# First cross-attention of a six-part model: score banks in two pairs, one shared bank, scores seven pairs ahead, keys and values in three buffers

## The diff under test

The scores alternate between banks 0, 1 and 2, 3, so that the scores of a pair wait for the maximum of the pair before the last; they run seven slots ahead. The transposed scores move to banks 4 and 5, the weighed values to 6, and all other uses share bank 7. Keys and values each have three buffers and semaphores of their own; the values move to a tensor of their own and the projection's weights into the freed space. The sums are now turned first (tokens on partitions), the reciprocal is taken of 112 x 16 numbers, and that is spread. GpSimd's 14 lag units lie 0, 5, 5, 4 ahead of the four norm roots instead of 4, 4, 4, 2.

```diff
-        PAIRS, AHEAD = B * 8, 5
+        PAIRS, AHEAD = B * 8, 7
 ...
-            for b in range(B):
-                if b >= 2:
-                    sp.wait_ge(st_ready, 8 * (b - 1))
-                ...  # keys of b into k_s[b % 2]
-                if b >= 2:
-                    sp.wait_ge(av_done, 4 * (b - 1))
-                ...  # values of b into v_t[b % 2]
+            for b in range(3):
+                load_keys(b)
+            sp.dma_start(wo4[:, :, :], dr["wo4"]).then_inc(wo_loaded, 16)
+            sp.wait_ge(y_copied, len(UNITS))
+            for b in range(3):
+                load_values(b)
+            moe_load(sp)
+            for b in range(3, B):
+                sp.wait_ge(st_ready, 8 * (b - 2))
+                load_keys(b)
+                sp.wait_ge(av_done, 4 * (b - 2))
+                load_values(b)
 ...
         def slot_uses(n):
-            if at % 2 and 0 <= n + 1 < PAIRS:
-                uses.append(("max", (n + 1) // 2))
+            if at % 2 and 0 <= n + 3 < PAIRS:
+                uses.append(("max", (n + 3) // 2))
+            if at == 0 and -1 <= b < B - QB - 1:
+                uses.append(("q", b + 5))
 ...
+            if at == 2 and 1 <= b <= B:
+                uses.append(("rs", b - 1))
+            if at == 4 and 1 <= b <= B:
                 uses.append(("sum", b - 1))
-            if at == 3 and 1 <= b <= B:
+            if at == 6 and 1 <= b <= B:
                 uses.append(("wo", b - 1))
 ...
         def xat_bank(kind, i):
-            return ps[5 + XAT_AT[(kind, i)] % 3]
+            return ps[4 + i] if kind == "q" and i < 4 else ps[7]
 ...
-                    if n >= 1:
-                        pe.wait_ge(max_done, n)
+                    if n >= 2:
+                        pe.wait_ge(max_done, n - 1)
-                ins = pe.matmul(ps[a][0:T, 0:S2], q_s[h, m, b * T:(b + 1) * T], k_s[h, b % 2, m, :],
+                ins = pe.matmul(ps[2 * (n % 2) + a][0:T, 0:S2], q_s[h, m, b * T:(b + 1) * T], k_s[h, b % 3, m, :],
 ...
+            def turn_sums(b):
+                bank = xat_claim(pe, "rs", b)
+                pe.wait_ge(ot_copied, b + 1)
+                for m in range(4):
+                    last = pe.matmul(bank[0:T, 4 * m:4 * m + 4], o_t[:, m * T:(m + 1) * T], ident[:, 16:P:32],
+                                     start=True, stop=True)
+                last.then_inc(rs_ready, 1)
+
             def spread_sums(b):
                 bank = xat_claim(pe, "sum", b)
-                pe.wait_ge(ot_copied, b + 1)
-                for r in range(4):
-                    last = pe.matmul(bank[32 * r:32 * r + 32, 0:4 * T],
-                                     ident[:, 32 * r + 16:32 * r + 17].to_broadcast([P, 32]), o_t[:, :],
-                                     start=True, stop=True)
+                pe.wait_ge(rs_done, RS_0 + b + 1)
+                for m in range(4):
+                    for r in range(4):
+                        last = pe.matmul(bank[32 * r:32 * r + 32, m * T:(m + 1) * T],
+                                         rs_s[:, 4 * m + r:4 * m + r + 1].to_broadcast([T, 32]),
+                                         ident[0:T, 0:T], start=True, stop=True)
 ...
-                        link(dve.reciprocal(o_n[:, :], xat_bank("sum", i)[:, 0:4 * T]))
-                        dve.tensor_tensor(o_n[:, :], o_t[:, :], o_n[:, :], ALU.mult).then_inc(divided, 1)
+                        dve.tensor_tensor(o_n[:, :], o_t[:, :], xat_bank("sum", i)[:, 0:4 * T], ALU.mult)\
+                            .then_inc(divided, 1)
 ...
-                for unit in range(4 * q, min(4 * q + 4, KC * KHIGH)):
+                for unit in range((0, 0, 5, 10)[q], (0, 5, 10, KC * KHIGH)[q]):
                     kernel_lags(pool, link, unit)
```

More of the change, by code:

```diff
@@ L86, in build @@
         q_s = sb("q_s", [P, 4, TOK], pool=xat)
-        wo4 = sb("wo4", [P, 4, D], pool=xat)
+        v_t = sb("v_t", [JR, 3, JC, 4 * P], pool=xat)
+        rs_s = sb("rs_s", [T, 16], pool=xat)
         e_t = sb("e_t", [P, 4, 2, JC * T], pool=xat)
         xd_end = XD[:, :, :].rearrange("p k n -> p (k n)")[:, 2048:2 * TOK]
-        nm_w = xd_end[:, 0:2 * P].rearrange("p (z n) -> p z n", z=2)
-        o_t = xd_end[:, 256:256 + 4 * T]
-        o_n = xd_end[:, 704:704 + 4 * T]
+        nm_w = xd_end[:, 0:4 * P].rearrange("p (z n) -> p z n", z=4)
+        o_t = xd_end[:, 512:512 + 4 * T]
+        o_n = xd_end[:, 960:960 + 4 * T]
         bq_s = sb("bq_s", [P, 4], pool=xat)
-        k_s = enc_w0[:, 0:8 * S2].rearrange("p (z m n) -> p z m n", z=2, m=4)
-        v_t = enc_w0[:, 8 * S2:8 * S2 + 3072].rearrange("p (z j n) -> p z j n", z=2, j=JC)
+        k_s = enc_w0[:, 0:12 * S2].rearrange("p (z m n) -> p z m n", z=3, m=4)
+        wo4 = enc_w0[:, 12 * S2:12 * S2 + 4 * D].rearrange("p (k n) -> p k n", k=4)
         kg = sb("kg", [P, 12, KC, NS], pool=xat)
@@ L740, in add_bias_rows @@
                 pool.wait_ge(norm_done, norm_value)
-                pool.wait_ge(xt_ready, norm_value)
+                pool.wait_ge(xt_ready, norm_value - 1 + KC)
             for q in range(NQ):
@@ L786, in build @@
             sem("kg_arg"), sem("kg_trig"), sem("kg_done"), sem("k_stored"))
-        PAIRS, AHEAD = B * 8, 5
-        kv_loaded, KV_0 = [z_ready, z_abs], len(UNITS)
+        PAIRS, AHEAD = B * 8, 7
+        k_loaded, K_0 = [z_ready, z_abs, bc_ready], (len(UNITS), len(UNITS), NQ)
+        v_loaded, V_0 = [bc_copied, bc_split, u_done], (NQ, NQ, len(UNITS))
+        rs_ready, rs_done, RS_0 = dA_ready, scan_done, 2 * len(UNITS)
         q_ready, q_copied = sem("q_ready"), sem("q_copied")
@@ L800, in xat_load, with load_keys, load_values @@
                 sp.dma_start(k_s[32 * r + 16:32 * r + 32, :, :, :].rearrange("p z m n -> p (z m n)"),
-                             dr["ones"][0].partition_broadcast(16))\
-                    .then_inc(wo_loaded, 16)
-            for b in range(B):
-                if b >= 2:
-                    sp.wait_ge(st_ready, 8 * (b - 1))
+                             dr["ones"][0].partition_broadcast(16)).then_inc(wo_loaded, 16)
+            def load_keys(b):
                 heads = dr["k_all"][b].rearrange("(m r d) n -> r d m n", m=4, r=4)
                 for r in range(4):
-                    sp.dma_start(k_s[32 * r:32 * r + 16, b % 2, :, :], heads[r]).then_inc(kv_loaded[b % 2], 16)
-                if b >= 2:
-                    sp.wait_ge(av_done, 4 * (b - 1))
[L811 to L817, removed]
+                    sp.dma_start(k_s[32 * r:32 * r + 16, b % 3, :, :], heads[r]).then_inc(k_loaded[b % 3], 16)
+            def load_values(b):
+                sp.dma_start(v_t[0:JR, b % 3, :, :].rearrange("p j n -> p (j n)"), dr["v_all"][b])\
+                    .then_inc(v_loaded[b % 3], 16)
+            for b in range(3):
[10 more added lines that the diff above has]
+                load_values(b)
             kernel_store(sp)
@@ L823, in slot_uses @@
             uses = []
-            if at % 2 and 0 <= n + 1 < PAIRS:
-                uses.append(("max", (n + 1) // 2))
[L826 to L831, removed]
+            if at % 2 and 0 <= n + 3 < PAIRS:
+                uses.append(("max", (n + 3) // 2))
+            if at == 0 and -1 <= b < B - QB - 1:
+                uses.append(("q", b + 5))
+            if n in (2, 4):
+                uses.append(("x1", n // 2 - 1))
+            if at == 2 and 1 <= b <= B:
+                uses.append(("rs", b - 1))
+            if at == 4 and 1 <= b <= B:
                 uses.append(("sum", b - 1))
-            if at == 3 and 1 <= b <= B:
+            if at == 6 and 1 <= b <= B:
                 uses.append(("wo", b - 1))
-            if at == 6 and b >= QB and b % QB == 0:
-                uses += [("xt", 2 * (b // QB) - 2), ("xt", 2 * (b // QB) - 1)]
+            if at in (2, 4) and b > QB and b % QB == 2:
+                uses.append(("xt", 2 * (b // QB) - 2 + (at == 4)))
+            if at == 6 and b == B:
+                uses += [("xt", 2 * NQ - 2), ("xt", 2 * NQ - 1)]
             return uses
@@ L841, in build @@
         XAT_AT = {u: i for i, u in enumerate(XAT_USES)}
-        XAT_FREED = {"q": (q_copied, 0), "max": (max_added, 0),
+        XAT_FREED = {"q": (q_copied, 0), "max": (max_added, 0), "rs": (rs_done, RS_0),
                      "sum": (divided, 0), "wo": (wo_added, 0), "xt": (xf_ready, 8), "x1": (xf_ready, 6)}
         def xat_bank(kind, i):
-            return ps[5 + XAT_AT[(kind, i)] % 3]
+            return ps[4 + i] if kind == "q" and i < 4 else ps[7]
         def xat_claim(pe, kind, i):
@@ L853, in xat_claim @@
                 pe.wait_ge(proj_added, B)
-            if n >= 3:
-                before, j = XAT_USES[n - 3]
+            if n >= 4:
+                before, j = XAT_USES[n - 1]
                 freed, base = XAT_FREED[before]
                 pe.wait_ge(freed, base + j + 1)
-            return ps[5 + n % 3]
+            return xat_bank(kind, i)
         def xat_pe(pe):
@@ L877, in score @@
```

(64 more changed lines are left out.)

## The computation

```python
q = (x @ Wq.T + bq).reshape(B, NQ, 16, 16)
k = (context @ Wk.T + bk).reshape(B, NKV, 16, 16)
v = (context @ Wv.T + bv).reshape(B, NKV, 16, 16)
attn = softmax(einsum('bihd,bjhd->bhij', q, k) / 4, axis=-1)
out = einsum('bhij,bjhd->bihd', attn, v).reshape(B, NQ, 256)
x = layernorm(x + out @ Wo.T + bo)
# before it: a selective scan; after it: top-2 of 8 experts, a 4-layer encoder,
# a second cross-attention with a long convolution, a gated mixer
```

## Baseline

| | |
|---|---|
| median of 3 executions | 2744.46 us (2738.45 to 2745.64) |
| profiled execution: own time, span | 2742.51 us, 2740.6 us |
| PE, PEld, DVE, ACT, POOL busy in the span | 79%, 55%, 59%, 27%, 33% |
| scores (L884): first, last start | 371.8, 785.8 us |
| value weighing of two pairs (L915), at the faster clock | 0.78 us |
| output projection of one batch row (L934) | 3.68 us at 588.08, 1.95 us at 788.99 |
| reciprocal of the spread sums (L1059), DVE | 2.96 us, one per batch row |
| PE and PEld before scores (L884), waiting for the DMA of values, 350 to 800 us | 51.6 + 41.7 us, 25 times |
| granted clock, 588 to 615 us | 0.82 |

### Profiler output for the unedited kernel

One profiled execution on the slowest core, in us unless ns is written; L12 is line 12 of the kernel. 1 busy time (PEld: TensorE's weight loads), 2 busy tenths in 40 slices (PEclk: granted clock), 3 DMA queues, 4 the chain that ended last, 5 costly groups with the idle time before them and its releaser, 6 DMA issues.

```text
span 2740.6 us, 36682 instructions
## 1 busy us (share of the span) xinstructions
PE 2173.6 (79%) x14852; PEld 1517.0 (55%) x14852; DVE 1608.5 (59%) x3034; ACT 734.0 (27%) x1387; POOL 894.8 (33%) x715
## 2 busy tenths in 40 slices
PE   7787777577669997899999999987666786767776
PEld 2333345455546665787888888776454553434532
DVE  7888835355542332455555565566399996455245
ACT  6545232223221122222222222222222221111122
POOL 7886349916300002343534434332200002110000
PEclk9888878788778998899999999998767657888987
DMA  4212233111110001000100100100331010400000
GB/s 135 80 47 85 76 61 105 35 52 46 41 38 30 1 1 73 1 1 1 60 1 1 60 1 1 45 1 1 90 68 34 26 30 24 95 0 0 1 0 27
DMA packets 63592, 101.22 MB, mean 37 GB/s; under 512 B 32361, under 2 KB 56930, under 8 KB 62210
## 3 DMA queue, kind: packets, MB, share of 16 engines
q1 hardware_dynamic: 63426, 98.90, 12.5%
HBM read 78.39 MB, written 20.50 MB: 36 GB/s over the span
## 4 chain that ended last, share of the span: by engine, by line
PE 58%; DVE 23%; POOL 7%; DMA 4%; ACT 4%; issue 3%; SPq 0%; POOLq 0%; DVEq 0%; ACTq 0%
PE PS L1422 8%; PE PS L1438 7%; PE PS L1178 4%; DVE st_h L682 4%; DVE top L2176 3%; PE PS L1157 3%; DVE w_s L2185 3%; PE PS L1339 3%; DMA enc_w<-v_all_scratch 3%; PE PS L884 2%; PE PS L2062 2%; DVE ln_st L265 2%; PE PS L2052 2%; PE PS L1367 2%; DVE XD L1039 2%
## 5 line engine op out<-in xcount | busy, mean ns | idle before, releaser
L284 POOL TENSOR_SCALAR ln_ve<-ln_mv 128x2 f32<-128x2 f32 (+1 forms) x91 | 20.2, 222 | 1491.4 <-DVE ln_mv L268 1491.2
L884 PE MATMUL PS<-enc_w,q_s 32*112 32x375 f32 x512 | 144.8, 604 | 120.3 <-DVE XD L1039 64.3
L1614 DVE TENSOR_TENSOR p_x<-PS,cols 128x1024 f32<-128x1024 f32 x112 | 129.3, 1217 | 147.6 <-PE PS L1384 147.6
L1676 POOL TENSOR_TENSOR q_x<-q_f,cols 128x2048 f32<-128x2048 f32 x56 | 208.7, 3746 | 9.7 <-ACT q_f L1534 9.7
L1039 DVE TENSOR_REDUCE XD<-PS 112x2 f32<-112x750 f32 x128 | 120.3, 940 | 140.0 <-PE PS L884 140.0
L682 DVE TENSOR_TENSOR_SCAN st_h<-dA,st_h 128x3584 f32<-128x3584 f32 x16 | 183.8, 11512 | 0.0
L1007 ACT ACTIVATE e_t<-PS 125x672 f32<-125x672 f32 x128 | 93.5, 730 | 287.0 <-PE PS L897 287.0
L774 POOL TENSOR_TENSOR st_h<-b_s,XD 128x896 f32<-128x896 f32 x56 | 166.3, 3005 | 8.1 <-PE PS L492 6.8
L884 PEld LDWEIGHTS PS<-enc_w,q_s 32*112 32x112 f32 x512 | 51.9, 200 | 162.7 <-DVE XD L1039 97.3
L1242 DVE SCALAR_TENSOR_TENSOR XA<-PS,gate_w,XA 112x256 f32<-112x256 f32 x128 | 61.9, 484 | 135.4 <-PE PS L1178 135.4
L1946 PE MATMUL PS<-dg,e_p 112*125 112x112 f32 x384 | 83.9, 415 | 66.1 <-ACT dg L2130 66.1
(11 more groups left out here) (351 smaller groups left out, 4905.5 us busy)
## 6 DMA issues: line engine op xcount, KB each, us to landing
v_all_scratch<-v_st SPq DMA_DIRECT2D x16, 750.0 KB
enc_w<-v_all_scratch SPq DMA_DIRECT2D x16, 750.0 KB
t_ring<-k_scratch SPq DMA_DIRECT2D x8, 784.0 KB, 12.2
enc_w<-in_enc_w SPq DMA_DIRECT2D x2, 3072.0 KB, 10.6
wc<-in_enc_w SPq DMA_DIRECT2D x2, 3072.0 KB, 10.7
k_all_scratch<-k_st SPq DMA_DIRECT2D x16, 375.0 KB
enc_w<-k_all_scratch SPq DMA_DIRECT2D x64, 93.8 KB
ctx_k<-in_ctx SPq DMA_DIRECT2D x16, 281.2 KB
```

Source lines behind the costliest of these rows:

```text
L884: ins = pe.matmul(ps[a][0:T, 0:S2], q_s[h, m, b * T:(b + 1) * T], k_s[h, b % 2, m, :], start=True, stop=True)
L1614: last = dve.tensor_tensor(p_x[:, m, :, :, :], ps[1][:, m * P:(m + 1) * P].rearrange("p (h i) -> p h i", i=16).unsqueeze(2) .to_broadcast( ...
L1676: last = pool.tensor_tensor(q_x[:, c, :, :].rearrange("p t (h i) -> p t h i", i=16), q_f[:, k % 2, c, :].rearrange("p (t i) -> p t i", i=1 ...
```

## Timing with the edit

The edit saved 2.9% of the run time.

The changed kernel takes 2662.43 us (median of 4 runs, 2660.98 to 2665.55) against 2742.63 us for the kernel before: ratio 0.971, 95% interval 0.9693 to 0.9727, or 80 us less. The forecast was 2648 us, 96 us less. The profiled execution's span fell from 2740.6 to 2663.7 us.

The account below looks back on a forecast made before the run. Three waits, not any engine's work, bound the stage: values' transfer, maximum, GpSimd's root. Sixteen rows save 86 us less some 8, GpSimd's order 16, later norms 2: 96 us, giving 2648 us, 8 times in 10 between 2626 and 2673.

Parts of the forecast that it names:

- the 8.2 us transfer: In each batch row: values' transfer, started once the row before is weighed, holds up the next scores; three buffers clear it.
- the old stall: At the first layer norm: 15.95 us wait for GpSimd's late root; GpSimd's new order was to give 16 us.
- the loop: Scores waiting for the maximum, 2.02 us a pair; with two bank pairs the exponential closes it at 1.82 us.
- 18.5 us: Batch row, projection to projection: 8 x 1.82 + 3.9 us instead of 23.9 us.
- The turned and the spread sums: Extra products on top of each batch row's slots: estimated 0.9 us turned and 1.1 us spread.
- the faster clock: In each batch row's sum: the projection was priced at the faster clock, 1.95 us.
- The forecast's terms: Whole stage: sixteen rows 86 us less some 8 for the first rows, GpSimd's order 16, later norms 2; 96 us.
- the later stalls: At the later norms: half-absorbed stalls whose removal was to give 2 us.
- the prediction's way to the other side: Single shared bank puts TensorE behind VectorE at every claim: 3 us a slot, eating 130 us, ending near 2780 us.

## Looking back

### Why the prediction was right in its direction and 16 us too hopeful

**Main cause.** The 80 us come from taking waits off the path of TensorE, and the one that decides is the wait of each row's first scores for that row's values, which they do not use. With loads of keys and values held back as two buffers would, and scores five pairs ahead, the changed kernel took 2651.9 us; with the scores made to wait for the values as well it took 2738.6 us, as slow as the kernel before. So the 86.7 us between them are what that wait is worth in the new layout, and with the wait in place the new banks, the small reciprocal and GpSimd's new order together gain nothing. In the kernel before, the wait shows 14 times, 51.6 us of idle TensorE in all; the 41.7 us before its weight loads are the same waits and do not add to them.

**The transfers, right effect and wrong reason.** The prediction said that three buffers give about a row of lead and so clear the 8.2 us transfer. The transfer did leave the path, but within the changed kernel it is enough that keys and values have semaphores of their own: at two buffers' lead and five pairs ahead nothing was lost. The weighing wants the values some seven slots after the first scores want the keys, and a transfer of 8 us fits in. Whether a third buffer would do it with one shared semaphore was not tried. The Trainium skill, DMA: Bandwidth & Descriptors, section Rules for kernel authors, says to issue a transfer early and to wait on its semaphore late; the two runs agree, 2651.9 against 2738.6 us.

**The same remedy alone is small.** Put into the kernel before, separate semaphores brought 19 us (ratio 0.993). There the scores then waited 2.89 us a row for VectorE's reciprocal of 448 columns (2.96 us), and the stall for GpSimd's root grew from 15.95 to 20.45 us. The change removes those too: the reciprocal is now one of 16 columns, 0.26 us. The waits overlap, so each part undone alone costs more than its share: 87 us for the wait for values, 30 for the second pair of score banks, 39 for GpSimd's order, with 80 us in all.

**GpSimd's order, undersized.** The prediction gave it 16 us, the old stall. With the old order put back into the changed kernel VectorE waited 35.35 us for the root and the kernel took 2701.6 us, 39 us more, since the faster rows ask for the root sooner and four lag units of 10.8 us still stand before it.

**Two pairs of score banks: the loop closed by another engine, the gain in other places.** The prediction took the loop from 2.02 to 1.82 us a pair, closed by the exponential, from slots at 794 us. Those lie behind the last scores (785.8 us) and carry none. With scores a slot takes 1.91 us, and TensorE's own work closes it: it is busy for all of the 35.69 us of two undisturbed rows (613.32 to 649.01 us) and waits only 2.4 us for exponentials in the whole stage. The 0.20 us a pair that was forecast comes to 26 us in 128 pairs. With the single pair's wait put back the kernel took 30 us more (2692.5 us), a like amount, but an undisturbed row rose only from 19.2 to 19.7 us: 12 of the 30 us lie in the first fill and 13 between the first and the last projection, 7 of them around the norms. The traces leave the other 5 to the time before the stage.

**The row, nearly right, in part by luck.** 18.5 us was forecast for every row, as eight slots of 1.82 us and 3.9 us for the projection and the sums, with no term for the query product. A row without one takes 17.84 us, one with it 19.2. The eight slots at 1.91 us are 0.7 us longer than forecast, and the products on top add 2.6 us in place of 3.9, so the two errors partly cancel. The turned and the spread sums measured 0.95 us each against estimates of 0.9 and 1.1.

**What failed: the rows around the norms, in a sum that stood at the faster clock and held no idle time there.** The forecast's terms, laid beside the two profiled executions, give 96 us against the 77 us by which their spans differ. For the six rows around the three inner norms they give 50 us (5.4 us a row, 16 for the root, 2 for the later stalls); these rows fell from 181.8 to 151.9 us and miss 20 of them. The last two rows were to save 11 us and saved 4, at a granted clock of 0.73. The four rows between the norms saved 20 of 22. The first fill and the first three rows saved 20 where the terms give 14, and 3 us lie outside the stage.

Those six rows take 26.8, 26.0, 25.3, 24.3, 26.5 and 22.9 us, 151.9 us, where undisturbed rows would take 4 x 19.2 + 2 x 17.8 = 112.5 us. The excess is 39 us. Windows of the kernel after, each over the two rows around a norm, the third over two undisturbed rows:

```profile
471.68:524.52 52.84, 47.91 (x570) 34.03 (x569) 22.32 (x43) 15.24 (x23) 44.36 (x39) 0.79 0.16 45
563.69:613.32 49.63, 44.69 (x570) 31.40 (x569) 22.09 (x43) 15.10 (x23) 41.47 (x35) 0.86 0.18 48
613.32:649.01 35.69, 35.69 (x554) 26.15 (x553) 19.11 (x31) 12.62 (x19) 11.02 (x13) 1.00 0.24 67
649.01:698.45 49.44, 45.40 (x562) 35.06 (x561) 22.09 (x43) 13.71 (x21) 41.27 (x35) 0.76 0.09 25
```

Behind the two times of the window stand its length, then TensorE's busy time, and the third from the end the granted clock. In the six rows TensorE is idle for 13.9 us, in the undisturbed ones for none. Up to 0.21 x 52.8 + 0.14 x 49.6 + 0.24 x 49.4 = 30 us are lost to its lower level of 1.2 GHz (a clock of 0.50 is that level throughout). Some 3 us are the turned residuals, six of 0.57 us. These are upper bounds, as a lower clock costs nothing in idle time; they add up to 47 us and cover the 39. How the 39 us divide among them is not shown. The Trainium skill, TensorE: Matmul & The Clock Gate, section HAM oscillation — how this bites in real kernels, counts half of the throttled time as lost; by it the estimate is the same 30 us, and no run here shows how much of it was really lost. Shorter windows show how the clock moves beside the idle time:

```profile
474.00:480.00 6.00, 2.37 (x30) 1.45 (x24) 4.38 (x16) 1.46 (x2) 2.35 (x3) 0.85 0.34 65
480.00:486.00 6.00, 5.98 (x46) 3.35 (x47) 1.01 (x2) 1.35 (x3) 5.92 (x3) 0.58 0.06 11
486.00:492.00 6.00, 6.00 (x85) 4.26 (x89) 3.16 (x7) 2.01 (x3) 5.45 (x8) 0.99 0.30 118
492.00:498.00 6.00, 6.00 (x101) 4.79 (x105) 2.86 (x5) 1.55 (x3) 5.84 (x4) 0.73 0.01 4
...
510.00:516.00 6.00, 5.57 (x73) 4.51 (x77) 2.32 (x4) 1.99 (x3) 5.69 (x6) 0.69 0.17 70
516.00:522.00 6.00, 5.16 (x56) 3.88 (x50) 1.74 (x3) 1.27 (x2) 5.52 (x7) 0.50 0.00 0
522.00:528.00 6.00, 6.00 (x64) 4.55 (x60) 1.36 (x2) 0.73 (x1) 5.77 (x4) 0.67 0.01 3
```

In the kernel before TensorE idled 29% of the stage, and slower products could fill idle time; now it is busy 94% of it, and a half-speed stretch in which it is busy lengthens the row. Over the whole 319 us, at a mean clock of 0.87, the upper bound of that loss is 41 us.

**What stays open** is what sets the clock back. When VectorE went on with the maxima and applied the norm three slots later, the norm's stall of 3.65 us was gone, and in the profiled execution the six rows took 136.5 us in place of 151.9; over the two rows at the first norm the granted clock was 0.94 instead of 0.79. So that stall does cost the rows beside it. But the other nine rows took 7 us longer, with windows at half speed in which TensorE never idled, the first fill and the time before the stage took 6 us longer, and the kernel was within its scatter of the change (2658.3 us). The remaining short waits there, 0.44 and 0.84 us for the shared bank before the turned residuals, were not taken away in any run. That bank was also the prediction's way to the other side, at 3 us a slot; slots with an extra product take 2.4 us, except the query product's of 3.3 us and the projection's of 3.5 us, and the average in undisturbed rows is 2.2 to 2.4 us, so it did not happen.

### What to carry to other kernels

Wait for a transfer where its data is read, and give operands that are read at different times semaphores of their own; count buffers only after that. When several waits cover one another, undoing one shows its value only in the kernel where the others are gone, so price a group of changes as a group. Once the waits are out and TensorE is the busy engine, price its low-clock stretches too: one that cost little while the engine had idle time then lengthens the kernel.

### What the runs showed of the hardware that was not expected

- The granted clock fell although the profile shows TensorE at work throughout: to 0.73 in 492 to 498 us, busy 6.00 of 6.00 us in that window and in the one before, and to 0.72 in 462 to 468 us, where every 6 us window since 378 us has it busy for all of its 6.00 us and those from 384 us on a clock of 1.00. What set it back is open.
- The loss from an idle TensorE was about twice its length in the row that was looked at: 3.91 us of waiting for values lengthened it by 7.4 us, 26.6 against 19.2 us.
- VectorE's reciprocal of 128 x 448 numbers took 2.96 us where the multiplication of the same shape took 0.62 us; the reciprocal of 112 x 16 took 0.26 us.
